# Flamingo block on one core: V bias moved behind the attention, every second V piece copied by ACT, LayerNorm rows on POOL, and a reordered hand-over to the routed chunks

### What does this kernel compute?

```python
q = (query @ Wq + bq).reshape(B, Nq, H, D).transpose(0, 2, 1, 3)
k = (key_value @ Wk + bk).reshape(B, Nkv, H, D).transpose(0, 2, 1, 3)
v = (key_value @ Wv + bv).reshape(B, Nkv, H, D).transpose(0, 2, 1, 3)
attn = softmax(clip(einsum('bhqd,bhkd->bhqk', q, k) * scale))
x = einsum('bhqk,bhkd->bqhd', attn, v).reshape(B, Nq, Cq) @ Wo + bo
...
shared = relu(normed @ sw1 + sb1) @ sw2 + sb2          # hidden 1024
routed = sum over the top 2 of 8 experts of comb * (relu(flat @ ew1 + eb1) @ ew2 + eb2)
...
x = x + tanh(g_xattn[0]) * attention(layernorm(x), ctx)
x = x + tanh(g_ffn[0]) * ffn(layernorm(x))
```

### What was edited?

1. bv is loaded as rows and transposed to a column `bv_col` with the other biases; V pieces are copied without it, and `heads_out` adds it when it splits the attention's output into `on_p`.
2. Of the four V pieces of a batch ACT copies numbers 1 and 3 (`act_alone`), DVE 0 and 2. The counts on `dve_read` and `act_read` follow.
3. The four tensor_scalars of `ln_x` go from DVE to POOL's `norm_x`; the next statistics wait for them, and stand before V piece 2 instead of 3.
4. Wo is split at batch 1's first context fill. bo and the two gates are loaded from POOL's queue instead of ACT's.
5. PE waits for the last pv read before the first results, not before the first hidden.
6. SP loads W1 of the second routed chunk and its x before the first one's biases and W2. `turn_at` of the last shared chunk before the routed ones is 6 instead of 5; DVE reads the logits at eighth 17 (PE's place stays 18); the slot table is one eighth earlier.
7. In an F chunk ahead of an H chunk `w1_low` stands at eighth 2 instead of 0.

```diff
+        bv_col = sb("bv_col", [P, KD])
...
-        bv_bc = sb("bv_bc", [P, 2, D], F32, qkv)
...
-        LN_AT, LN_LAST, STATS_AT = (K, 2), (K, 0), (V, 3)
+        STATS_AT = (V, 2)
...
+        def act_alone(f):
+
+            return PREP[f][1] == V and PREP[f][2] % 2 == 1
...
-        LAST_AT = [3, 4, 16, 16, 18, 20]
-        ZEROS_AT, LAST_NORM, SLOTS_AT = 10, 12, (21, 22)
+        LAST_AT, LAST_READ = [3, 4, 16, 16, 18, 20], [3, 4, 16, 16, 17, 20]
+        ZEROS_AT, LAST_NORM, SLOTS_AT = 10, 12, (20, 21)
...
-            return 5 if i == AHEAD - 1 else 4 if one_tile(i) else 2 if i == 0 or one_tile(i - 1) else 3
+            return 6 if i == AHEAD - 1 else 4 if one_tile(i) else 2 if i == 0 or one_tile(i - 1) else 3
...
             load_slot(0)
+            load_w1(2)
+            load_slot(1)
             load_biases(1)
             load_w2(1)
-            load_slot(1)
-            load_w1(2)
...
                 pool.wait_ge(rstd_done, rounds[0])
+                for t in range(QT):
+                    last = nc.gpsimd.tensor_scalar(normed[:, n * QT + t, 0:D], x_sb[:, n * QT + t, :], mv[:, 0, t, 0:1],
+                                                   rs[:, 0, t:t + 1], ALU.subtract, ALU.mult)
+                    if t < QT - 1:
+                        step(last)
+                last.then_inc(xn_done, 1)
...
+            for dst, src in ((bo_bc[:, :], row(bo)), (g_bc[:, 0:1], row(g_xattn)), (g_bc[:, 1:2], row(g_ffn))):
+                pool.dma_start(dst, src).then_inc(loaded_small, 16)
...
-            for dst, src in ((bv_bc[:, 0, :], row(bv)), (bv_bc[:, 1, :], row(bv)), (bo_bc[:, :], row(bo)),
-                             (g_bc[:, 0:1], row(g_xattn)), (g_bc[:, 1:2], row(g_ffn))):
-                act.dma_start(dst, src).then_inc(loaded_small, 16)
+            bv_parts = bv.rearrange("(l k u h d) -> k h l u d", l=2, k=KD, u=2, h=2)
+            for k in range(KD):
+                for h in range(2):
+                    act.dma_start(bias_rows[2 * KD + nb + k:2 * KD + nb + k + 1, 64 * h:64 * h + 64], bv_parts[k, h]
+                                  ).then_inc(loaded_bias, 16)
...
+                if kind == V:
+                    nc.scalar.activation(v_sb[n][:, 2 * j:2 * j + 2, :, 0:DH].rearrange("p t h d -> p (t h) d"),
+                                         bank.rearrange("p (h d) -> p h d", d=DH), ACT.Copy).then_inc(act_read, 1)
+                    continue
...
-            SPLIT_AT = {(0, TC, 0): (W_K, wk_p), (0, K, 0): (W_V, wv_p), (0, K, 1): (W_Q, wq_p), (0, K, 3): (W_O, wo_p)}
+            SPLIT_AT = {(0, TC, 0): (W_K, wk_p), (0, K, 0): (W_V, wv_p), (0, K, 1): (W_Q, wq_p), (1, TC, 0): (W_O, wo_p)}
...
-                    dve.wait_ge(loaded_bias, 80)
+                    dve.wait_ge(loaded_bias, 16 * 9)
...
-                    split(on_p[0][:, k, :], on_p[1][:, k, :], o_c[k][:, :]).then_inc(on_split, 1)
+                    step(v.tensor_scalar(on_p[0][:, k, :], o_c[k][:, :], bv_col[:, k:k + 1], None, ALU.add))
+                    settle()
+                    v.scalar_tensor_tensor(on_p[1][:, k, :], o_c[k][:, :], bv_col[:, k:k + 1],
+                                           on_p[0][:, k, :].bitcast(F32), ALU.add, ALU.subtract).then_inc(on_split, 1)
...
-                    if q == 0 and CHUNKS[i][0] == F:
+                    if CHUNKS[i][0] == F and q == (2 if one_tile(i + 1) else 0):
                         w1_low(s + 1)
...
                     pe.wait_ge(h_split, (i + 1) * HM // 2)
+                    if i == 0:
+                        pe.wait_ge(pv_read, B * GROUPS)
...
-                pe.wait_ge(pv_read, B * GROUPS)
                 for i in range(len(CHUNKS)):
```

More of the change, by code:

```diff
@@ L409, in flamingo_block, with reads @@
         CHECK_1, CHECK_2, SQUARE_W = (B - 1, N, 2), (B - 1, V, 3), 3
+        def act_alone(f):
+            return PREP[f][1] == V and PREP[f][2] % 2 == 1
         def acts(f):
-            return sum(kind in BY_ACT for _, kind, _ in PREP[:f + 1])
+            return sum(PREP[k][1] in BY_ACT or act_alone(k) for k in range(f + 1))
+        def reads(f):
+            return sum(not act_alone(k) for k in range(f + 1))
         def at(n, kind, j):
@@ L562, in write_rows @@
                     else:
-                        sp.wait_ge(dve_read, at(*STAGED[s]) + 1)
+                        sp.wait_ge(dve_read, reads(at(*STAGED[s])))
                     src = stage_p[s % DEEP][part][:, :].bitcast(F32)
@@ L897, in _ @@
         def _(act):
-            def row(v):
-                return v.rearrange("(a n) -> a n", a=1).to_broadcast([P, v.shape[0]])
             nb = HM * (E + 1)
@@ L913, in _ @@
             for f, (n, kind, j) in enumerate(PREP):
-                if kind not in BY_ACT:
+                if kind not in BY_ACT and not act_alone(f):
                     continue
@@ L954, in _ @@
                 if (n, kind, j) == (0, TX, 1):
-                    act.wait_ge(loaded_small, 16 * 5)
-                    nc.scalar.activation(junk[:, 512:512 + D], bv_bc[:, 0, :], ACT.Square,
+                    act.wait_ge(loaded_small, 16 * 3)
+                    nc.scalar.activation(junk[:, 512:512 + KD], bv_col[:, :], ACT.Square,
                                          accum_out=sums[:, B + 1:B + 2]).then_inc(sums_done, 1)
@@ L1097, in ln_x_stats @@
                 stat_rounds[0] += 1
-            def ln_x(n):
-                dve.wait_ge(rstd_done, stat_rounds[0])
-                for t in range(QT):
-                    last = v.tensor_scalar(normed[:, n * QT + t, 0:D], x_sb[:, n * QT + t, :], mv[:, 0, t, 0:1],
-                                           rs[:, 0, t:t + 1], ALU.subtract, ALU.mult)
-                    if t < QT - 1:
-                        step(last)
-                last.then_inc(xn_done, 1)
             def prep(f):
@@ L1127, in prep @@
                 elif kind == V:
-                    last = v.tensor_tensor(v_sb[n][:, 2 * j:2 * j + 2, :, 0:DH].rearrange("p t h d -> p (t h) d"),
-                                           bank.rearrange("p (h d) -> p h d", d=DH),
-                                           bv_bc[:, :, :].rearrange("p t (h d) -> p (t h) d", d=DH), ALU.add)
+                    last = v.tensor_copy(v_sb[n][:, 2 * j:2 * j + 2, :, 0:DH].rearrange("p t h d -> p (t h) d"),
+                                         bank.rearrange("p (h d) -> p h d", d=DH))
                 else:
@@ L1140, in check_ahead @@
             def check_ahead():
-                dve.wait_ge(dve_read, at(B - 1, N, 1) + 1)
+                dve.wait_ge(dve_read, reads(at(B - 1, N, 1)))
                 step(v.memset(checks[:, :], 0.0))
@@ L1150, in check_parts @@
             def check_parts(f):
-                dve.wait_ge(dve_read, f + 1)
+                dve.wait_ge(dve_read, reads(f))
                 settle()
@@ L1330, in _ @@
                     step(v.tensor_copy(qk_col[:, :], pv[:, 0:2 * KD]))
+                    step(v.tensor_copy(bv_col[:, :], pv[:, 2 * KD + nb:3 * KD + nb]))
                     v.tensor_copy(rw_t[:, :, :], pv[:, P:P + KD * E].rearrange("p (k e) -> p k e", k=KD)
@@ L1366, in _ @@
                     check_sum()
-            dve.wait_ge(dve_read, FILLS)
+            dve.wait_ge(dve_read, reads(FILLS - 1))
+            dve.wait_ge(act_read, acts(FILLS - 1))
             v.memset(pv[:, :], 0.0).then_inc(pv_clear, 1)
@@ L1624, in _ @@
                         norm_mlp(B - 1)
-                    for k, when in enumerate(LAST_AT):
+                    for k, when in enumerate(LAST_READ):
                         if when == at_e:
@@ L1719, in prep @@
                 if f >= 8:
-                    pe.wait_ge(dve_read, f - 7)
+                    if act_alone(f - 8):
+                        pe.wait_ge(act_read, acts(f - 8))
+                    else:
+                        pe.wait_ge(dve_read, reads(f - 8))
                 if kind == TX:
@@ L1740, in prep @@
                     pe.wait_ge(w_split, 1)
-                    pe.wait_ge(dve_read, at(n, TC, 2 * half + 1) + 1)
+                    pe.wait_ge(dve_read, reads(at(n, TC, 2 * half + 1)))
                     for i, (w, c) in enumerate(pairs_of(wk_p, slice(m * P, (m + 1) * P),
@@ L1806, in pair_scores @@
                 if u < 3:
-                    pe.wait_ge(dve_read, last_in(u) + 1)
+                    pe.wait_ge(dve_read, reads(last_in(u)))
+                    pe.wait_ge(act_read, acts(last_in(u)))
                 else:
```

16 lines of the change are left out of this document (9 added, 7 removed).

### Where does the old version spend its time?

The page is one execution under the profiler, slowest core; times in us unless marked ns, Lnnn a source line. Parts: engine busy times, 40 slices in busy tenths (PEclk is TensorE's granted clock), DMA queues, the critical chain, the costliest instruction groups (busy, mean ns, idle before and its releaser), DMA issues.

```text
span 673.2 us, 13111 instructions
## 1 busy us (share of the span) xinstructions
PE 637.5 (95%) x4733; PEld 451.6 (67%) x4733; DVE 419.2 (62%) x780; ACT 529.7 (79%) x852; POOL 145.8 (22%) x161
## 2 busy tenths in 40 slices
PE   5899889999999999999999988999999999999995
PEld 4778722223333323333499988999989999899995
DVE  5899720103434333335877748888787888878776
ACT  4467669999999899999673548887979888887850
POOL 3211060000403110410240400233332323333100
PEclk8899969999999999999999999999999999999998
DMA  7899910948397683932110986777778777784183
GB/s 246 297 306 280 369 42 1 118 62 102 80 266 134 118 104 38 142 101 88 29 44 1 216 294 197 243 236 259 248 251 267 250 248 243 246 271 158 49 269 128
DMA packets 75220, 118.52 MB, mean 176 GB/s; under 512 B 10932, under 2 KB 55944, under 8 KB 73992
## 3 DMA queue, kind: packets, MB, share of 16 engines
q1 hardware_dynamic: 66640, 102.38, 55.6%
q0 software_dynamic: 4416, 13.13, 6.9%
q10 hardware_dynamic: 4088, 2.05, 1.2%
HBM read 86.01 MB, written 31.52 MB: 175 GB/s over the span
## 4 chain that ended last, share of the span: by engine, by line
PE 47%; DVE 18%; ACT 14%; issue 9%; DMA 6%; SPq 3%; POOL 1%; ACTq 0%; POOLq 0%; DVEq 0%
PE pv L1827 19%; PE sc L1793 14%; DVE w_p L1418 4%; PE sc L1698 4%; ACT h_f L1012 3%; ACT h_p L1015 3%; ACT w_p L966 3%; PE pv L1951 2%; SPq L534 2%; DVE h_p L1549 2%; ACT w_p L972 2%; PE sc L1951 2%; DVE x_sb L1605 2%; PE mb L1698 1%; DVE w_p L1423 1%
## 5 line engine op out<-in xcount | busy, mean ns | idle before, releaser
L982 ACT ACTIVATE prob<-sc 128x1024 f32<-128x1024 f32 x172 | 169.1, 1178 | 11.5 <-PE sc L1793 11.5
L1012 ACT ACTIVATE h_f<-sc,b_sb 128x256 f32<-128x256 f32 (+1 forms) x232 | 93.2, 474 | 72.2 <-DVE h_p L1549 21.7
L1698 PE MATMUL sc<-xt_p,w_p 128*128 128x256 f32 x1104 | 140.9, 284 | 4.1 <-DVE xt_p L1071 3.0
L1698 PEld LDWEIGHTS sc<-xt_p,w_p 128*128 128x128 f32 x1104 | 133.5, 190 | 7.1 <-DVE xt_p L1071 5.1
L1793 PEld LDWEIGHTS sc<-q_stack,k_stack 48*128 48x128 f32 x512 | 45.7, 187 | 113.6 <-ACT prob L982 62.8
L854 POOL DMA_INDIRECT y_tok<-y_sb,y_row x36 | 70.8, 1968 | 189.5 <-DVE y_sb L1569 184.9
L1793 PE MATMUL sc<-q_stack,k_stack 48*128 48x512 f32 x512 | 107.8, 481 | 1.9 <-ACT prob L982 1.0
L1015 ACT ACTIVATE h_p<-sc,b_sb 128x256 fp32r<-128x256 f32 (+1 forms) x232 | 94.6, 492 | 0.0
L1827 PE MATMUL pv<-prob,v 128*17 128x512 f32 x688 | 92.0, 608 | 0.2
L1549 DVE TENSOR_TENSOR h_p<-h_f,h_p 128x512 fp32r<-128x512 f32 x104 | 70.1, 687 | 31.0 <-ACT h_p L1015 30.9
L982 ACT ACTIVATE clip<-sc 128x1024 f32<-128x1024 f32 x84 | 87.9, 1182 | 1.7 <-PE sc L1793 1.7
(11 more groups left out here) (271 smaller groups left out, 660.3 us busy)
## 6 DMA issues: line engine op xcount, KB each, us to landing
w_raw<-in_L_ffn_ew SPq DMA_DIRECT2D x42, 1024.0 KB, 5.6
k_stack<-k_rows SPq DMA_DIRECT2D x36, 256.0 KB, 10.5
k_rows<-stage_p SPq DMA_DIRECT2D x24, 256.0 KB, 4.6
q_stack<-q_rows SPq DMA_DIRECT2D x36, 128.0 KB, 11.1
y_tok<-zero_t POOLq DMA_DIRECT2D x8, 512.0 KB, 19.9
w_raw<-in_L_ffn_sw SPq DMA_DIRECT2D x4, 1024.0 KB, 6.7
y_all<-y_tok SPq DMA_DIRECT2D x8, 512.0 KB, 8.6
x_in<-slot_x SPq DMA_DIRECT2D x15, 257.0 KB, 2.7
```

Of the source, the lines that this page charges most:

```text
L982: nc.scalar.activation(prob_3[w % 3][u % 2][:, :, :], sc[u % 3][:, :, :], ACT.Exp, scale=SCALE).then_inc(exp_done, 1)
L1012: last = nc.scalar.activation(copy[:, m % len(ms), :], src[:, m % len(ms), :], ACT.Relu, bias=b1_sb[s % 3][:, m:m + 1])
L1698: last = mm(dst, lhs(a, k), rhs(b, k), start=(i == 0), stop=(i == len(todo) - 1))
```

### What were the times without the change?

| what | value |
|---|---|
| device time, median of 3 runs | 675.39 us (673.48 to 675.87) |
| the profiled execution's own time | 674.95 us |
| its span, first to last instruction | 673.2 us |
| PE busy | 637.5 us, 95% of the span |
| ACT busy | 529.7 us, 79% |
| DVE busy | 419.2 us, 62% |
| POOL busy | 145.8 us, 22% |

### What was expected?

PE's waits in the preparation, hand-over and routed chunks were taken as what is left to gain. Terms -1.8 - 0.6 - 1.2 - 2.7 - 2.9 = -9.2 us from 675.39 gave 666.2 us, range 662.0 to 671.5.

### Faster or slower?

Faster: a run takes 0.97% less time than it did.

| | before | after |
|---|---|---|
| device time, median | 675.1 us (673.48 to 675.87, 4 runs) | 668.24 us (668.06 to 668.72, 4 runs) |
| ratio | | 0.9903, interval 0.9883 to 0.9922 |
| span of the profiled execution | 673.2 us | 666.6 us |
| DVE busy / ACT busy / POOL busy | 419.2 / 529.7 / 145.8 us | 410.1 / 533.7 / 154.8 us |

What follows compares the result with a forecast made beforehand.

Steps and rivals of the forecast that it cites:

- Part 6: Hand-over into the routed chunks: earlier masks, x_in and W1 shorten PE's waits, -2.7 us, ends -0.8 and -3.5.
- Part 7: Routed chunks: W1's low part behind two splits shrinks PE's four W2 waits, -2.9 us, ends 0 and -3.6.
- Part 1: Start of preparation: Wo split moved, normed rows on POOL at 0.94 us each, -1.8 us; -4.0 at DVE's own 0.41 us.
- Part 3: Last batch of the preparation: earlier statistics let POOL's normed keep step with PE, -0.6 us, ends 0 and -1.2.
- Part 5: Small ones (bias loads, moved broadcast loads, bv at output, pv wait): 0, bounded by +1 and -0.8 us.
- an attention that starts less than 1 us earlier: Sign of being wrong, at the attention's start; if right, its first scores come some 3.6 us earlier.
- Part 4: End of the preparation: two V pieces leave DVE's last stretch for ACT, -1.2 us.
- Part 2: Middle batches of the preparation: DVE loses work, but PE is full and ACT's added copies are hidden, 0 us.
- W1 lands no earlier: Rival at the hand-over: transfers share engines or ACT stands behind the biases; part 6 shrinks to -0.8, 668.1 us, chance 0.12.
- POOL takes 1.5 us per operation: Rival on the normed rows: parts 1 and 3 then give nothing, 668.6 us, chance 0.15.
- POOL did not reach 2.1 us: Rival at first and last batches' normed rows: POOL stalls, gains used up at 2.1 us per operation, kernel slower, chance 0.04.
- PE's waits for w_p and for the split of the second chunk's x: Rival in parts 6 and 7: these waits have another last releaser, scheduling does nothing, -3.6, 671.8 us, chance 0.06.

Runs made afterwards that it cites:

- e1: The changed kernel with the three broadcast loads (bo, two gates) back on ACT's queue behind the bias rows: 669.84 us, ratio 0.9889 to the kernel before.
- e2: The changed kernel with the three broadcast loads still on POOL's queue, but behind its first copy of ctx: 669.15 us, ratio 0.9873 to the kernel before.
- the repeat: c_after, the changed kernel run again unaltered in the second series, on another chip than the first and third: 669.98 us, ratio 0.9866 to the kernel before.
- e3: The changed kernel with the normed rows of all batches back on DVE at their old places: 666.52 us, ratio 0.9825 to the kernel before.
- e5: The changed kernel with normed rows back on DVE and the three broadcast loads behind POOL's first copy of ctx: 663.0 us, ratio 0.9763 to the kernel before.
- e8: e5 with every V piece copied by DVE again, bv still added at the output: 667.99 us, ratio 0.9843 to the kernel before.
- e9: e5 with the next batch's statistics back ahead of the fourth V piece, as before the change: 664.94 us, ratio 0.9799 to the kernel before.
- c_e5: e5 run again unaltered in the third series, over more rounds: 664.38 us, ratio 0.9795 to the kernel before.
- e7: The kernel before with only SP's order at the second routed chunk changed, W1 ahead of biases and W2: 674.64 us, ratio 0.9947.
- e6: The kernel before with only W1's low part moved to the third eighth of chunks whose next is small: 674.01 us, ratio 0.9929.
- e4: The kernel before with only the hand-over and routed-chunk edits and the pv wait at its first use: 673.24 us, ratio 0.9923.

### Why was the prediction right and wrong?

**The time** was inside the range, 2.0 us above the forecast. Parts 6 and 7 carried it; parts 1, 3 and 5 failed. One of the prediction's own signs of being wrong came in, an attention that starts less than 1 us earlier: its first exponential begins at 89.02, 88.74 before. Parts 4 and 6 gave more than forecast in the profiled pair; as far as that is the luck of one execution (below), the nearness of the sum is luck too.

*Part 5 is the step that failed most:* "Small ones: 0", bounded by +1 for loads that land late. In the profiled pair the first K product came 3.15 us later, at 14.70. With the loads moved it comes at 12.28 and 12.32 (e1, e2), so the loads cost 2.4 us there, and 1.2 against the repeat (13.51); Wk itself was 1.7 to 2.0 us early against the repeat's. The prediction asked what the moved loads would be late for; it did not ask what they would make late. Wk stands ahead of every K and V product, and the loads were issued at 1.87 to 3.73 us, beside Wk's issue (1.55 to 3.39) and ahead of Wv's (4.07).

*Part 1, POOL's price:* 0.94 us was taken from the nearest row, with one pointer scalar; the operation has two and took 1.22 us (19.6 us for 16), with 0.1 between them: 5.20 for four, 3.8 forecast. It is the same in all four batches, so the direction "unstretched" held and the base was too small. The Trainium skill's "GPSIMD Engine Reference", § 4.1, sends elementwise work to VectorE, and the trace bears it out (1.22 against 0.41 us); the estimate of 0.38 us from its § 3.1 is not borne out for this form, and the measurement decides. The Wo split's wait did go, as forecast, and e3 and e5 show what it is worth without POOL: from the first K product to the second batch's transposes 13.4 and 13.9 us, 17.6 before, 16.9 in the changed kernel. So POOL's rows gave back 3.0 to 3.5 us of a gain of about 4, and in the repeat (18.5 us) all of it. The end of -4.0 that the prediction gave part 1 at DVE's own price is about what e3 shows, 4.2 in this stretch. Near the forecast of -1.0 the profiled pair came by two errors: the rows took 1.4 us longer, but the 1.1 us charged for the slow clock was not paid there, with a granted clock of 1.00 in 28 to 30 us; in the repeat it was.

*Part 2, middle batches 0:* the changed kernel's middle came out +0.26 although the 1.01 us wait for ctx_x went, so over 1 us was lost, the most of it the 1.16 us for xn_p. That the statistics stand ahead of xn_p was told in part 3 only as a gain for the last batch. e8 shows that DVE is not idle cover in these batches, e9 that this place gives nothing on balance.

*Part 3:* the last batch's wait went from 1.20 to 0.96, 0.2 of the 0.6. Little of the rest is POOL's: with the rows on DVE the wait is 0.86 to 0.88 (e3, e5, c_e5). By e9, where it is 1.36, the earlier statistics are worth 0.5 there; what holds the other 0.87 is open.

*Part 4:* -2.46 for a forecast of -1.2. By e8 the V pieces are 1.0 of it, which is what the prediction had reckoned. The landing of the slot was 1.0 us shorter; it was 4.8 to 6.5 us over all profiles that show it, so that part belongs to no edit with certainty. At landings of the same length (4.84 to 4.91 us) the tail is 13.0 us in c_after and c_e5, 14.1 in e8 and 14.3 in e7, which has the preparation of before: the V pieces make about 1 us of it whichever is compared.

*Part 6* by its steps: masks gone, W1's load next to x_in, ACT stopped by the biases, the 1.77 us gone; e7 bears out the W1 step alone. That x_in's wait went altogether is the favourable end of a range: with 1.4 to 2.9 us of it in the other profiles the part was worth about 1.8 us in the second series (67.25 us from the output product to the second chunk, 69.08 in e6) and 0.3 in e4. The step that failed in it is that x_in gains the 0.76 us of the scatter: the scatters came 0.84 us earlier, x_in in the ten profiles no earlier.

*Part 7* came out by its own reckoning: the four waits went, 3.6 us, x's split added 0.45 (five waits of 1.65 us, 1.2 before), 3.15 in sum; 2.9 was forecast.

Of the rivals, "W1 lands no earlier" at 668.1 lay nearest to the time, but by chance: ACT did stand behind the biases, 4.23 us, and part 6 still gave 3.71 us in that profile, not 0.8. "POOL takes 1.5 us per operation" at 668.6 was half right for its reason, 1.22 us and the 0.1 between. The others fell: POOL did not reach 2.1 us, and PE's waits for w_p and for the split of the second chunk's x went as forecast.
